# Row softmax laid out anew: context product first in its slot, projections in pieces, exponentials two heads ahead

## The edit

The change keeps every computation and moves it in the order of each engine's program, or to another engine:

- DVE: `normalise` stands first in its slot, before the masking; the copies of turned tiles stand before the masking too, and there are 16 in a batch (`DVE_TILES`) where there were 8; `invert` comes one slot earlier; residual, second norm and the gate softmax have other slots, `affinity` comes a batch later.
- ACT: exponentials are two heads ahead (`XLEAD = 2`), with 8 copies fewer; `copy_parts` stands at the end of the slot in which `turn_parts` is done, not one slot later.
- PE: `values` stands between the first and the second tile of turned rows, the two halves of `scores` together after the second; `project_q` and `project_out` can be issued in halves.
- POOL: it takes `add_q`, `low_q` and `x2_out` from DVE.
- SyncE: the loads of x and of the residual rows are issued at slot 0, not at slot 4.

```diff
-DVE_TILE = 1
-DVE_SLOTS = (0, 1, 2, 4, 7, 9, 11, 13)
+XLEAD = 2
+DVE_TILES = {0: (0, 1, 2), 1: (1,), 2: (1,), 6: (1, 2), 7: (0, 1), 8: (0,), 10: (2,), 11: (1,), 12: (1,), 13: (0,), 14: (0,), 15: (1,)}
...
@@ POOL
+                def add_q(b):
+                    hold(ahead_free, F_USES * b + F_USES)
+                    hold(qsin_done, 2 * b + 2)
+                    nc.gpsimd.tensor_tensor(q_cos[:], q_cos[:], q_rot[:], ALU.add).then_inc(qsum_done, 1)
+
+                def low_q(b):
+                    hold(qhi_done, b + 1)
+                    nc.gpsimd.tensor_tensor(q_lo[:], q_cos[:], q_hi[:], ALU.subtract).then_inc(qlo_done, 1)
...
+                    for c in range(QC):
+                        nc.gpsimd.tensor_scalar(x2o[:, c], x2[:, c], flag[:, 3, c:c + 1], None, ALU.add).then_inc(x2o_done, 1)
...
@@ ACT
                         def next_exp(qc):
-                            if t + 1 < H:
-                                exp(b, t + 1, qc)
+                            if t + XLEAD < H:
+                                exp(b, t + XLEAD, qc)
                             elif not last:
-                                exp(b + 1, 0, qc)
+                                exp(b + 1, t + XLEAD - H, qc)
...
-                            if pc == 0 and t % HG == 1:
-                                if t > HG:
-                                    copy_parts(b, t // HG - 1)
-                                elif not first:
-                                    copy_parts(b - 1, NG - 1)
...
+                        if t % HG == 0:
+                            if t >= HG:
+                                copy_parts(b, t // HG - 1)
+                            elif not first:
+                                copy_parts(b - 1, NG - 1)
...
@@ DVE
                     for t in range(H):
 
+                        if t % HG == 0:
+                            if t >= 2 * HG:
+                                normalise(b, t // HG - 2)
+                            elif not first:
+                                normalise(b - 1, t // HG + 2)
+                        for pc in range(KC // 2):
+                            if on_dve(t, pc):
+                                empty(b, t, pc)
                         if not last and t + MLEAD == H:
                             mask_queries(b + 1)
...
-                            if qc == 0 and on_dve(t, DVE_TILE):
-                                empty(b, t, DVE_TILE)
-                        if t % HG == 0:
-                            if t >= 2 * HG:
-                                normalise(b, t // HG - 2)
-                            elif not first:
-                                normalise(b - 1, t // HG + 2)
-                        if t % HG == HG - 1:
+                        if t % HG == 2:
                             invert(b, t // HG)
...
@@ PE
                         turn_rows(b, t, 0)
-                        next_scores(0)
-                        turn_rows(b, t, 1)
-                        next_scores(1)
                         if t % HG:
                             last_values()
+                        turn_rows(b, t, 1)
+                        next_scores(0)
+                        next_scores(1)
                         turn_rows(b, t, 2)
                         if t % HG == 0:
                             last_parts()
...
-                            if t in (2, 4):
-                                project_q(b + 1, t // 2 - 1)
+                            if t in (2, 3):
+                                project_q(b + 1, 0, t - 2)
+                            if t == 4:
+                                project_q(b + 1, 1, 0)
+                                project_q(b + 1, 1, 1)
...
+                            if t == 5:
+                                project_out(b - 1, 0, 0, last)
+                                project_out(b - 1, 0, 1, last)
                             if t in (6, 7):
-                                project_out(b - 1, t - 6, last)
-                            if t in (11, 12):
-                                turn_x2(b - 1, t - 11)
-                            if t == 13:
+                                project_out(b - 1, 1, t - 6, last)
+                            if t in (10, 12):
+                                turn_x2(b - 1, t // 2 - 5)
+                            if t == 14:
                                 logits(b - 1)
```

More of the change, by code:

```diff
@@ L361 @@
 VPART = KC // (HG - 1)
-DVE_TILE = 1
-DVE_SLOTS = (0, 1, 2, 4, 7, 9, 11, 13)
+XLEAD = 2
+DVE_TILES = {0: (0, 1, 2), 1: (1,), 2: (1,), 6: (1, 2), 7: (0, 1), 8: (0,), 10: (2,), 11: (1,), 12: (1,), 13: (0,), 14: (0,), 15: (1,)}
+DVE_ALL = sum(len(pcs) for pcs in DVE_TILES.values())
 F_XT, F_Q, F_USES = 0, 2, 4
@@ L440, in on_dve, with opens, quad_emptied @@
         def on_dve(h, pc):
-            return pc == DVE_TILE and h in DVE_SLOTS
+            return pc in DVE_TILES.get(h, ())
         def emptied(n):
             b, h, pc = n // NT, n % NT // (KC // 2), n % (KC // 2)
-            dve = len(DVE_SLOTS) * b + sum(on_dve(k, DVE_TILE) for k in range(h)) + (pc >= DVE_TILE and on_dve(h, DVE_TILE))
+            dve = DVE_ALL * b + sum(on_dve(k // (KC // 2), k % (KC // 2)) for k in range(n % NT + 1))
             return (t_dve, dve) if on_dve(h, pc) else (t_act, n + 1 - dve)
+        def opens(h, pc):
+            start, k = h // HG * HG * (KC // 2), h * (KC // 2) + pc
+            return all(on_dve(i // (KC // 2), i % (KC // 2)) != on_dve(h, pc) for i in range(start, k))
+        def quad_emptied(b, q):
+            tiles = [tile_of(b, HG * q, 0) + i for i in range(HG * (KC // 2))]
+            last = {emptied(n)[0].name: emptied(n) for n in tiles}
+            return last.values()
         def every_batch(start, body, end):
@@ L506, in body @@
                             load_k(b + 1, t + 6 - H)
+                        if t == 0 and not last:
+                            load_x(b + 2)
+                        if t == 0 and not first:
+                            load_res(b - 1)
                         if t == 2 and not last:
@@ L510, in body @@
                             load_v(b, 1)
[L511 to L514, removed]
                         if t == 12 and not last:
@@ L549, in sines, with x2_out @@
                     nc.gpsimd.tensor_tensor(rot, rot, sin[:, None, 0:S].broadcast_to((P, 2, S)), ALU.mult).then_inc(qsin_done, 1)
+                def add_q(b):
[5 more added lines that the diff above has]
+                    nc.gpsimd.tensor_tensor(q_lo[:], q_cos[:], q_hi[:], ALU.subtract).then_inc(qlo_done, 1)
+                def x2_out(b, j):
+                    flag = flags_sb[:, j]
+                    hold(rest_free, R_USES * b + R_Y + 3)
+                    hold(flag_step, 5 * b + 5)
+                    hold(out_stored, 16 * b)
+                    for c in range(QC):
+                        nc.gpsimd.tensor_scalar(x2o[:, c], x2[:, c], flag[:, 3, c:c + 1], None, ALU.add).then_inc(x2o_done, 1)
                 def spread_parts(b, q):
@@ L573, in start @@
                         sines(0, n)
+                    add_q(0)
+                    low_q(0)
                     for g in range(NG):
@@ L581, in body @@
                             spread_parts(b, t // HG)
+                        if not last:
+                            if t in (3, 4):
+                                sines(b + 1, t - 3)
+                            if t == 4:
+                                root(b + 2, 0, 2 if first else 2 * b + 1)
+                            if t == 5:
+                                add_q(b + 1)
+                            if t == 7:
+                                low_q(b + 1)
+                                stack_q(b + 1, 0)
+                                stack_q(b + 1, 1)
                         if not first:
-                            if t == 10:
-                                root(b - 1, 1, 2 * b + 1)
-                            if t == 11:
+                            if t == 8:
+                                root(b - 1, 1, 2 * b + 1 if last else 2 * b + 2)
+                            if t == 9:
+                                x2_out(b - 1, 1 - j)
                                 store_rows(b - 1)
-                            if t == 13:
                                 store_out(b - 1)
                         if not last:
-                            if t in (3, 5):
-                                sines(b + 1, t // 2 - 1)
                             if t == 9:
-                                stack_q(b + 1, 0)
-                                stack_q(b + 1, 1)
                                 stack_q(b + 1, 2)
@@ L597, in body @@
                                 stack_q(b + 1, 3)
-                            if t == 15:
-                                root(b + 2, 0, 2 if first else 2 * b + 2)
                 def end():
                     root(B - 1, 1, 2 * B)
+                    x2_out(B - 1, (B - 1) % 2)
                     store_rows(B - 1)
@@ L642, in empty @@
```

(81 more changed lines are left out.)

24 lines of the change are left out of this document (9 added, 15 removed).

## The computation

```python
Q = rope(proj(layernorm(x), W_q)); K = rope(proj(ctx, W_k)); V = proj(ctx, W_v)
scores = einsum('bhqd,bhkd->bhqk', Q, K) / sqrt(32)
scores = where(mask == 0, -inf, scores)
attn = softmax(scores, axis=-1)
x = x + tanh(g_xattn) * (einsum('bhqk,bhkd->bhqd', attn, V) merged @ W_o.T)
affinity = softmax(layernorm(x) @ gate_w.T)          # b, s, 8
gating, idx = top_k(affinity.T, 56)                  # per batch and expert
h = silu(x_in @ w_gate.T) * (x_in @ w_up.T)          # 8 experts, inner size 2048
x = x + tanh(g_ffn) * scatter_add(gating * (h @ w_down.T))
```

## Where the time went without the edit

| | before |
|---|---|
| time, median of 3 (range) | 1975.56 us (1974.62 to 1976.33) |
| profiled execution, span | 1975.7 us |
| PE busy | 1774.2 us (90%) |
| DVE busy | 1011.5 us (51%) |
| ACT busy | 867.6 us (44%) |
| POOL busy | 204.7 us (10%) |

### One profiled run, no edit

One profiled execution on the slowest core, in us unless ns is written; L12 is line 12 of the kernel. 1 busy time (PEld: TensorE's weight loads), 2 busy tenths in 40 slices (PEclk: granted clock), 3 DMA queues, 4 the chain that ended last, 5 costly groups with the idle time before them and its releaser, 6 DMA issues. The chain is left out here.

```text
span 1975.7 us, 28464 instructions
## 1 busy us (share of the span) xinstructions
PE 1774.2 (90%) x10502; PEld 1555.4 (79%) x10502; DVE 1011.5 (51%) x1737; ACT 867.6 (44%) x1547; POOL 204.7 (10%) x286
## 2 busy tenths in 40 slices
PE   7999966888887888888469999999999999999995
PEld 6989865666666676666269999999999999999995
DVE  6666644656656566475335354443535445354441
ACT  3232312857666667577034343333434334343340
POOL 0000002202202112020010020200202001020101
PEclk9999986999999999999679999999999999999998
DMA  5545447545555455442043353432534334353431
GB/s 220 194 181 187 174 154 185 122 103 130 141 134 136 102 136 144 99 122 75 24 162 108 106 144 114 127 125 96 145 115 133 112 103 142 106 142 114 117 107 19
DMA packets 76187, 251.87 MB, mean 127 GB/s; under 512 B 10784, under 2 KB 10784, under 8 KB 74816
## 3 DMA queue, kind: packets, MB, share of 16 engines
q1 hardware_dynamic: 64096, 216.55, 36.4%
q0 software_dynamic: 12000, 34.12, 7.3%
HBM read 188.01 MB, written 51.61 MB: 121 GB/s over the span
## 5 line engine op out<-in xcount | busy, mean ns | idle before, releaser
L1352 PE MATMUL gu_ps<-xs_hi,ws_hi 128*128 128x448 f32 x1024 | 372.3, 364 | 3.0 <-DVE xs_lo L1287 3.0
L1354 PE MATMUL gu_ps<-xs_hi,ws_lo 128*128 128x448 f32 x1024 | 372.4, 364 | 0.0
L1353 PE MATMUL gu_ps<-xs_lo,ws_hi 128*128 128x448 f32 x1024 | 371.0, 362 | 0.0
L741 DVE CUSTOM_DVE_ANT_0 sm<-m_ps,mq 112x752 f32<-112x752 f32 x256 | 235.5, 937 | 205.7 <-PE m_ps L1012 203.6
L1282 DVE TENSOR_TENSOR ws_lo<-w_raw,ws_hi 128x1024 fp32r<-128x1024 f32 x192 | 235.4, 1226 | 188.6 <-ACT ws_hi L1232 186.9
L1232 ACT ACTIVATE ws_hi<-w_raw 128x1024 fp32r<-128x1024 f32 x192 | 201.8, 1051 | 163.8 <-PE y_ps L1371 146.6
L1028 PEld LDWEIGHTS t_ps<-cst,sm 112*125 112x125 f32 x1536 | 216.9, 196 | 60.9 <-issue 44.9
L645 ACT ACTIVATE e_t<-t_ps 125x448 f32<-125x448 f32 x320 | 171.3, 541 | 202.1 <-PE t_ps L1028 202.1
L1028 PE MATMUL t_ps<-cst,sm 112*125 112x112 f32 x1536 | 247.3, 287 | 11.0 <-issue 7.2
L638 ACT ACTIVATE sm<-sm,least 112x752 f32<-112x752 f32 x256 | 234.3, 916 | 7.7 <-DVE least L741 7.7
L1352 PEld LDWEIGHTS gu_ps<-xs_hi,ws_hi 128*128 128x128 f32 x1024 | 192.7, 188 | 15.4 <-issue 3.3
(11 more groups left out here) (125 smaller groups left out, 2368.1 us busy)
## 6 DMA issues: line engine op xcount, KB each, us to landing
w_raw<-wstream SPq DMA_DIRECT2D x192, 512.0 KB, 3.5
ks<-k_split SPq DMA_DIRECT2D x192, 188.0 KB, 6.1
k_split<-k_split SPq DMA_DIRECT2D x32, 752.0 KB, 3.5
v_rows<-v_out SPq DMA_DIRECT2D x16, 750.0 KB
vs<-v_rows SPq DMA_DIRECT2D x16, 750.0 KB
c_raw<-ctxT SPq DMA_DIRECT2D x7, 1500.0 KB, 12.8
qs<-q_hi POOLq DMA_DIRECT2D x64, 112.0 KB, 2.9
mq_raw<-maskq SPq DMA_DIRECT2D x8, 656.2 KB, 11.1
```

Of the source, the lines that this page charges most:

```text
L741: nc.vector.tensor_tensor_reduce(sm[:, h % SR, qc].rearrange("p (a n) -> p a n", a=2), m_ps[qc][0:QP, :, 0:KN], mq[:, qc].rearrange("p (a ...
L1352: nc.tensor.matmul(o, w_hi[s][:, w], xs_hi[:, c], start=(c == 0), stop=False)
L1353: nc.tensor.matmul(o, w_hi[s][:, w], xs_lo[:, c], start=False, stop=False)
L1354: mm = nc.tensor.matmul(o, w_lo[s][:, w], xs_hi[:, c], start=False, stop=(c == DC - 1))
```

## Measured

Run time went down by 4.1%.

| | before | after |
|---|---|---|
| time, median of 4 | 1975.35 us | 1893.78 us |
| ratio, 95% interval | | 0.9586 (0.9569 to 0.9603) |
| profiled span | 1975.7 us | 1891.3 us |
| PE busy (10502 matmuls in both) | 1774.2 us | 1751.9 us |
| PE idle (span less busy) | 201.5 us | 139.4 us |

The change gained 81.6 us. The profiled spans differ by 84.4 us: 62.1 us of it is idle time of PE, and 22.3 us is time in which PE was busy, with the same matmuls in both. All of it lies in the attention stage. From the first turned tile to the end of the stage there were 655 us before (329 to 984 us) and 569 us after (331 to 900 us).

What follows compares the result with a forecast made beforehand. The prediction took PE as pacing the attention stage, with some 83 us idle over eight batches. Removing 63.6 us of product wait, less a quarter for new stalls, gave about 47 us gain: 1928 us, between 1905 and 1955.

Steps and rivals of the forecast that it cites:

- The wait for the product goes: Attention stage: PE's wait for DVE's context product before turning reciprocal sums, 57.6 us in 29 times, disappears, worth 63.6 us.
- A quarter of it comes back as new small stalls: A quarter of the 63.6 us returns: copies queued behind exponentials or maskings, and slot 0's three copies ahead of the masking.
- the other waits of PE stay: The sum credited only the product wait; PE's 7.5 us wait for ACT's copy of the sums was to stay in part.
- PE's busy time stays as it is: Unstated assumption in the attention stage: PE busy 59.6 us in a 70 us window at clock 0.93, with no change priced.
- The idle time available: PE in the attention stage: 10.4 us in 70 idle, some 83 us over eight batches of a 560 us stage.
- The busy time of DVE: DVE per batch: gains 5.0 us of copies, loses two query operations and two output additions, staying under 43 us in 62.
- Relief of ACT and exponentials two heads ahead: ACT loses eight copies a batch, 4.3 us; with exponentials two heads ahead PE should not wait for them.
- POOL has slots to spare for the moved chores: Operations moved from DVE take about 2.3 us each on POOL, which has slots to spare.
- The feared loss: DVE copies ahead of masking delay score tiles: 16 stalls of 0.6 us per batch, 77 us, time 1989 us; slower 0.07.

## Review

### Why the time fell by more than forecast

The forecast was 1928 us, 47 us faster, in a range of 1905 to 1955 us. The time was 1893.78 us: faster as said, but by 81.6 us, outside the range.

**The main cause.** PE sets the pace of the attention stage and stood idle in several chains at once. The change shortened all of them together: idle time of PE fell from 201.5 to 139.4 us, and PE's busy time from 1774.2 to 1751.9 us. Three parts are shown to be needed. With the context product put back behind the masking, all else changed, the kernel took 1978.3 us, the whole gain lost. With the copy of the reciprocal sums on ACT one slot later it took 1952.9 us, 59.1 us lost. With the whole softmax part changed (place of the product, copies, sums, order of PE, exponentials) but the chores of the neighbouring batches (their projections, norms and gates) in their old slots and on their old engines it took 1946.5 us, 30.7 us better than before, so the new places of the chores bring the other 52.7 us, although they carry a loss of 21.9 us in them (below). These places include projections issued in halves and earlier loads, which were not tried apart. The parts don't add up, since each removes a wait that comes back under another name while the others stand: the product moved first in the kernel before, with nothing else, took 60.7 us of wait down to 10.9 us and brought 18.7 us.

**The wait for the product goes, some 64 us: right.** It was 60.7 us in 31 waits and is 1.1 us in one, 59.6 us less.

**A quarter of it comes back as new small stalls, and the other waits of PE stay: this step failed.** New stalls came, and more than the 16 us forecast: PE now waits 21.5 us for tiles copied by DVE (0.8 us before) and 3.7 us for tiles copied by ACT. But the sum had no term for the other waits that the change shortens. The product with the values waited 20.4 us and waits 7.5 us, the output projection 8.1 us and 0.9 us, and the turned tiles lost 7.2 us put down to issue. These named waits together fell by 62.5 us (86.9 us less, 24.4 us more), and PE's idle time fell by 62.1 us where the sum said 47.

**PE's busy time stays as it is: not said, but built into the sum, and the larger miss.** It fell by 22.3 us with the same matmuls. Part of that is the granted clock, which the forecast had before it (0.93 in its window of 70 us) and gave no price. The mean granted clock of the whole execution was 0.959 before and is 0.964 after; with a lower level of half speed that is 162 us and 136 us at this level, and 26 us less of it are worth about 13 us of busy time, an estimate from these clocks and spans. The remaining 9 us or so are open: the order of PE put back alone changed the busy time by only 1.0 us, though at a higher clock (0.969), and by the same estimate the kernel with exponentials one head ahead has a like surplus with PE's order unchanged.

A stall of PE can cost twice: once for the wait, and again for what runs at 1.2 GHz behind it. With the product put late again, PE's own program unchanged, idle time grew by 42.7 us and busy time by 43.0 us, and the granted clock from 390 to 870 us was 0.90 where it was 0.99. The mean of the whole execution was 0.944, and the estimate made as above gives 43 us of busy time, which is what was measured. It isn't always so: the sums copied late cost 46.4 us of idle and 13.6 us of busy time, and the old order of PE 6.9 and 1.0 us. That the chip's TensorE has two clock levels, with the lower one after idle time, is also in the Trainium skill ("TensorE: Matmul & The Clock Gate", "What's actually happening"). By that rule a stall that brings the clock down is worth more than its length, and the trace with the late product agrees.

**The idle time available was read too small.** The forecast took the stage for 560 us with 70 us in a batch and 83 us of idle. It is 655 us from the first turned tile (at 329 us, not 370), with 79.8 us in a batch, and PE was busy for 534.3 us of it, so 120.7 us were idle. The busy time of DVE, put under 43 us in a batch of 62, was too small for the same reason: it is 52.3 us in a batch of 67.4. Neither number is a term of the sum. A stage has to be measured from its first to its last instruction, not from the window that was asked for.

**Relief of ACT and exponentials two heads ahead: no part in it.** With the eight copies of before on DVE the kernel took 1890.2 us, with exponentials one head ahead 1892.2 us, both like the 1893.8 us of the change. The order of PE within a slot is worth 9.7 us (1903.5 us without it).

**POOL has slots to spare for the moved chores: true of POOL, wrong for the kernel.** With these three operations (the sum and the low half of the queries, and the output addition) back on DVE, in the same slots, the kernel took 1871.9 us. So on POOL they cost 21.9 us. They stop operations of DVE while they run: a flag operation of 0.17 us took 2.20 us, the busy time of DVE was 1045.1 us without them and 1044.9 us with them, and PE waited 21.5 us for tiles copied by DVE, 13.7 us with the three back on DVE. They are also slower in themselves, which made PE wait 2.6 us longer for the first queries.

**The feared loss did not come.** Copies ahead of the masking were to hold up the single-buffered score tiles. PE waited 0.8 us for them in the whole run. The mechanism is real, though, and the new order of PE hides it: with the old order put back PE waited 17.6 us for the masked score tiles, in 26 waits, and the kernel took 1903.5 us.

### What to carry to other kernels

When the pacing engine waits in several chains, the size of the largest named wait doesn't say what its removal brings: here 60.7 us of wait were worth 18.7 us when the product alone was moved, and 84.5 us when the product was put back late in a kernel in which all the other chains had been shortened. For each wait that goes, read what ends next behind it, and put a price on the granted clock as well, from a stretch with the stall and one without. An operation moved to an idle engine has to be priced by what it does to its neighbour too: in this kernel POOL was idle for most of the time, and three operations moved there still cost 21.9 us, in part because they ran beside short, urgent work of DVE.

### What the runs showed of the hardware that was not expected

- A POOL operation on two SBUF operands (128 x 896, 2.08 us) held a DVE operation on 112 x 2 numbers for its whole length: 2.20 us, against 0.17 us for its like before and after it. It did so in seven batches of eight; in the last, in which POOL has no such operation, the same line took 0.17 us. The Trainium skill ("SBUF — State Buffer", "Who interferes with whom") has the two engines share a port pair that one of them holds for a whole instruction; by that rule the other blocks fully and is not slowed in proportion, and the trace agrees. That section also gives the pair to the one that issues first; here the record of the DVE operation starts 0.09 us before that of POOL (564.57 and 564.66 us), and it is DVE that is held, so the starts in the trace don't tell who goes first. The masking of scores, with one operand in PSUM, was not lengthened: 935 ns on average with the chores on POOL, 934 ns without.
- Less idle time did not by itself mean a higher clock. The kernel with the softmax part alone had 157.1 us of idle time of PE and a granted clock of 0.94 from 390 to 870 us; the one before had 201.5 us and 0.96; the changed kernel with the old order of PE had 146.3 us and 1.00, against 139.4 us and 0.99 with the new one. Why the waits that were left cost more clock was not isolated.
- The same three operations are slower on POOL in themselves: 2.06 and 2.08 us against 1.09 us for 128 x 896, and 1.65 us against 0.48 us for 112 x 512 with one tensor operand.
